# A seventh pass of the down projection in seven products, with eight chunks left plain

**Profiler page.** The page is one execution under the profiler, slowest core; times in us unless marked ns, Lnnn a source line. Parts: engine busy times, 40 slices in busy tenths (PEclk is TensorE's granted clock), DMA queues, the critical chain, the costliest instruction groups (busy, mean ns, idle before and its releaser), DMA issues.

```text
span 1680.0 us, 24319 instructions; the slowest of 8 cores (1674.9 to 1680.0 us)
## 1 busy us (share of the span) xinstructions
PE 1632.7 (97%) x7769; PEld 752.0 (45%) x7848; DVE 1051.9 (63%) x1508; ACT 582.6 (35%) x946; POOL 123.8 (7%) x238
## 2 busy tenths in 40 slices
PE   3999999999999999999999999999999999999997
PEld 1544444444444444444444444444444444444443
DVE  4876554546764676577568557756856775655357
ACT  1643777755542222221222123122222212222014
POOL 0000100000010101010101000010101010101000
PEclk7999999999999999999999999999999999999999
DMA  9752752123485436553552645264364436454964
GB/s 230 232 95 52 118 95 38 26 51 112 140 186 116 82 70 101 101 92 60 101 101 52 115 85 101 51 115 86 67 110 86 90 55 122 80 96 77 230 162 158
DMA packets 42602, 173.75 MB, mean 103 GB/s; under 512 B 4848, under 2 KB 4976, under 8 KB 37488
## 3 DMA queue, kind: packets, MB, share of 16 engines
q0 software_dynamic: 33408, 121.65, 41.7%
q1 hardware_dynamic: 9072, 50.53, 8.9%
HBM read 277.02 MB, written 16.78 MB: 175 GB/s over the span
## 4 chain that ended last, share of the span: by engine, by line
PE 88%; DVE 6%; DMA 2%; issue 2%; ACT 2%; DVEq 0%; ACTq 0%; POOL 0%; SPq 0%; POOLq 0%
PE ps L777 43%; PE ps L783 17%; PE ps L711 5%; PE ps L700 5%; PE ps L553 4%; PE ps L903 4%; PE ps L747 2%; PE ps L675 2%; PE ps L646 2%; DMA xt<-x_tiles 2%; DVE bn L954 1%; PE ps L538 1%; DVE h1t L963 1%; DVE out_tm L1440 1%; DMA wvb<-wv_pe 1%
## 5 line engine op out<-in xcount | busy, mean ns | idle before, releaser
L777 PE MATMUL ps<-h,wpair 128*128 128x512 f16 x976 | 220.6, 379 | 0.0
L777 PE MATMUL ps<-h,wrow 128*128 128x512 f16 x976 | 220.6, 379 | 0.0
L777 PE MATMUL ps<-f,wpair 128*128 128x512 f16 x976 | 220.6, 379 | 0.0
L1209 DVE TENSOR_TENSOR wrow<-wpair 128x2048 bf16<-128x2048 bf16 x61 | 74.7, 1225 | 142.6 <-PE ps L777 142.6
L1647 ACT COPY ps<-ps 128x512 f32<-128x512 f32 x109 | 62.1, 570 | 248.4 <-PE ps L783 191.5
L777 PEld LDWEIGHTS ps<-h,wrow 128*128 128x128 bf16 x976 | 95.5, 98 | 115.1
L777 PEld LDWEIGHTS ps<-f,wpair 128*128 128x128 bf16 x976 | 95.5, 98 | 115.1
L777 PEld LDWEIGHTS ps<-h,wpair 128*128 128x128 bf16 x976 | 95.5, 98 | 115.2
L507 POOL DMA_DIRECT2D wpair<-wgu_pe x128 | 68.4, 543 | 838.7 <-PE ps L777 356.3
L711 PE MATMUL ps<-wob,qyh 128*128 128x512 bf16 x500 | 118.2, 379 | 1.6 <-DVE qyh L1145 1.0
L700 PE MATMUL ps<-h1own,wqp 128*128 128x512 f16 x384 | 113.8, 379 | 2.7 <-ACT zi L1581 2.1
(11 more groups left out here) (185 smaller groups left out, 2130.4 us busy)
## 6 DMA issues: line engine op xcount, KB each, us to landing
wpair<-wgu_pe POOLq DMA_DIRECT2D x128, 512.0 KB, 7.6
wpair<-wd_pe POOLq DMA_DIRECT2D x64, 512.0 KB, 7.4
xt<-x_tiles SPq DMA_DIRECT2D x15, 1024.0 KB, 7.1
wqp<-wq_pe POOLq DMA_DIRECT2D x16, 512.0 KB, 6.2
wob<-wo_t POOLq DMA_DIRECT2D x16, 512.0 KB, 12.6
xo<-x_tiles SPq DMA_DIRECT2D x8, 1024.0 KB, 6.7
x2s<-row SPq DMA_DIRECT2D x8, 1024.0 KB, 8.9
x2r<-x2s SPq DMA_DIRECT2D x8, 1024.0 KB, 27.5
```

The source lines that it names most:

```text
L777: mm = t.matmul(bk, weights[:, c * 128:(c + 1) * 128], moving(c), start=(first and c == 0), stop=(c == 7), skip_group_check=True)
L1209: v.tensor_tensor(wrow.ap(), p.ap()[:, 1024:3072], _ap(p, 0, [[4096, 128], [3072, 2], [1, 1024]]), ALU.add).then_inc(v_p52, 1)
```

**Timings so far.**

| | us |
|---|---|
| median of three runs | 1680.82 (1680.42 to 1681.34) |
| the profiled execution, its time | 1681.56 |
| its span on the slowest core | 1680.0 |
| PE busy | 1632.7 (97%) |
| VectorE busy | 1051.9 (63%) |
| ScalarE busy | 582.6 (35%) |

**Task.**

```python
def _L0_ffn_ref(h_shard, w_gate_up, w_down):   # h [4, 2048, 2048]
    gate_up = einsum('bsh,oh->bso', h_shard, w_gate_up)   # w_gate_up [16384, 2048]
    gate, up = split(gate_up, 2, axis=-1)                 # 8192 each
    h = silu(gate) * up
    return einsum('bsi,hi->bsh', h, w_down)               # w_down [2048, 8192]

x = x + layernorm(attention(layernorm(x), Wq, Wk, Wv, Wo))
x = x + layernorm(_L0_ffn_ref(layernorm(x), w_gate_up, w_down))
```

**Modification.** Chunks 48 to 55 become a seventh pass in seven products, and `down` keeps chunks 56 to 63. The pass opens after step `g` 56, so that seven `g` steps follow it in place of fifteen. `down` loads 8 weight units in place of 16 and has 2 groups of four matmuls per bank in place of 4. The gathers, the row statistics, the normalisation and the residual keep their number, order and engine. `settle` has the same additions, two calls in each of four `g` steps in place of one in each of eight.

```diff
--- before.py
+++ after.py
@@ -143,7 +143,7 @@
 
 FU = [(0, 0), (1, 0), (2, 0), (0, 1), (1, 1), (2, 1)]
 NFU = len(FU)
-NPASS = 6
+NPASS = 7
 
 
 def sequence():
@@ -183,13 +183,13 @@
 
 def slot(j):
 
-    q, i = (j // 8, j % 8) if j < 48 else (6, j - 48)
-    return i if q == 6 else q % 2 if i == 0 else i + 1
+    q, i = divmod(j, 8)
+    return q % 2 if i == 0 else i + 1
 
 
 def freed(j):
 
-    q = min(j // 8, 6) - (2 if j % 8 == 0 and j <= 48 else 1)
+    q = j // 8 - (2 if j % 8 == 0 else 1)
     return XOF["d", q, 1, 3] + 1 if q >= 0 else 0
 
 
@@ -377,7 +377,7 @@
     ka_b1, ka_b2, ka_b3, ka_b4 = S("ka_b1"), S("ka_b2"), S("ka_b3"), S("ka_b4")
     kv_f, kv_p1, kv_p52, kv_p76, kv_seed = S("kv_f"), S("kv_p1"), S("kv_p52"), S("kv_p76"), S("kv_seed")
     kv_11, kv_22 = S("kv_11"), S("kv_22")
-    p_g, p_u, p_w, p_o = S("p_g"), S("p_u"), S("p_w"), S("p_o")
+    p_g, p_u, p_o = S("p_g"), S("p_u"), S("p_o")
     p_m4, p_m3, p_m1, p_m5, p_m2, p_m6, p_m7 = (S("p_m4"), S("p_m3"), S("p_m1"), S("p_m5"), S("p_m2"), S("p_m6"),
                                                 S("p_m7"))
     a_t, a_c, a_s1, a_g1, a_s2, a_g0 = S("a_t"), S("a_c"), S("a_s1"), S("a_g1"), S("a_s2"), S("a_g0")
@@ -398,11 +398,6 @@
         if b < 3:
             return p_u, FU.index((b, 1)) + 1
         return p_m7, XOF[e if e[0] == "g" else e[:3] + (3,)] + 1
-
-    def down_used(r):
-
-        hb, k = divmod(r, 4)
-        return p_w, hb * 3 + k + 1 if k < 3 else (hb + 1) * 8
 
     def loaded(n):
 
@@ -505,15 +500,10 @@
                     kk = 2 * e[1] + e[3]
                     src = wd[16 * (kk // 4) + 4 * (2 * e[2] + i) + kk % 4, :, :]
                 g.dma_start(out=ring(n), in_=src).then_inc(d_w[n % NRING], 16)
-        for r in range(16):
+        for r in range(8):
             n = final_unit(r)
-            if r < 8:
-                g.wait_ge(*block_used(NB - 4 + r // 2))
-            elif (r - 8) % 4 < 3:
-                g.wait_ge(p_w, (r - 8) // 4 * 3 + (r - 8) % 4 + 1)
-            else:
-                g.wait_ge(p_o, (r - 8) // 4 * 8 + 8)
-            g.dma_start(out=ring(n), in_=wd[48 + r, :, :]).then_inc(d_w[n % NRING], 16)
+            g.wait_ge(*block_used(NB - 4 + r // 2))
+            g.dma_start(out=ring(n), in_=wd[50 + 4 * (r // 2) + r % 2, :, :]).then_inc(d_w[n % NRING], 16)
 
 
     def tensor_program(t):
@@ -896,19 +886,19 @@
         m5267(NX - 1)
 
         def down(hb, k, tt, bk):
-            n = final_unit(hb * 4 + k)
+            n = final_unit(hb * 2 + k)
             for i in range(4):
                 ic = 4 * k + i
-                at = slot(48 + ic) * 1024 + tt * 128
+                at = slot(56 + ic) * 1024 + tt * 128
                 mm = t.matmul(bk, a_sb.ap()[:, at:at + 128], ring(n)[:, i * 512:(i + 1) * 512],
-                              start=(ic == 0), stop=(ic == 15), skip_group_check=True)
+                              start=(ic == 0), stop=(ic == 7), skip_group_check=True)
             return mm
 
         for hb in range(2):
-            for k in range(4):
-                t.wait_ge(*loaded(final_unit(hb * 4 + k)))
+            for k in range(2):
+                t.wait_ge(*loaded(final_unit(hb * 2 + k)))
                 if hb == 0:
-                    t.wait_ge(v_a, 126 if k == 0 else 128 if k == 3 else 96 + 8 * k + 8)
+                    t.wait_ge(v_a, 126 if k == 0 else 128)
                 for tt in range(8):
                     if k == 0 and hb == 0 and tt == 4:
                         t.wait_ge(a_g1, g_of(NX - 1) + 1)
@@ -921,17 +911,15 @@
                     elif k == 0 and hb:
                         t.wait_ge(v_of, tt + 1)
                     mm = down(hb, k, tt, DB[tt])
-                    if k == 3:
+                    if k == 1:
                         mm.then_inc(p_o, 1)
-                if k < 3:
-                    mm.then_inc(p_w, 1)
         for tt in range(8):
             for hb in (2, 3):
                 m = 2 * tt + hb - 2
                 t.wait_ge(v_of, 8 + m + 1)
-                for k in range(4):
+                for k in range(2):
                     if tt == 0:
-                        t.wait_ge(*loaded(final_unit(hb * 4 + k)))
+                        t.wait_ge(*loaded(final_unit(hb * 2 + k)))
                     mm = down(hb, k, tt, DB[m % 8])
                 mm.then_inc(p_o, 1)
 
@@ -1391,7 +1379,7 @@
             if is_g(x - 1):
                 finish_g(x - 1)
                 j = XS[x - 1][1]
-                if j < 48 and j % 8 >= 4:
+                if j < 56 and j % 8 >= 4:
                     mix_rows(j)
                 if x + 1 < NX and opens(x + 1):
                     unit4(XS[x + 1][1], 0)
@@ -1401,8 +1389,9 @@
                 finish_d(x - 1)
             if not is_g(x) and e[2] == 1 and e[3] == 0:
                 unit67(e[1], 1)
-            if is_g(x) and 50 <= e[1] < 58:
-                settle(e[1] - 50)
+            if is_g(x) and 57 <= e[1] < 61:
+                settle(2 * (e[1] - 57))
+                settle(2 * (e[1] - 57) + 1)
         finish_g(NX - 1)
 
         def gather(m, hb, tt, bk):
```

**Estimate beforehand.** TensorE bound both places before, VectorE the last half after: 48.4 us for the new pass less 28.3 from the tail (92 for 120.3) is 20 more, plus 1 for clock and loads, giving 1702 us, range 1697 to 1708.

**After the run.** Run time went up by 1.1%.

The kernel takes 1699.96 us (median of five runs). The ratio to the kernel before is 1.0113, with a 95% interval of 1.0093 to 1.0133: it is slower by 19 us. A kernel's time is the median of its executions; in some of them the cores of one or both dies showed a lower granted clock and took longer, and without these the medians are 1680.82 us before and 1699.93 after, 19.1 us apart, and at most 0.5 us lower than the ones given in the experiments. TensorE has less to do: its weight loads, one for each matmul, fell from 7848 to 7816, which are the 32 matmuls fewer (its busy time, 1632.7 us before and 1630.4 now, shows less than their 6.9 us, because 79 matmul records are missing from the trace before). All the same, the span of the slowest core grows from 1680.0 to 1698.1.

The account below looks back on a forecast made before the run.

Parts of the forecast that it names:

- The saving on TensorE, 32 matmuls or 6.9 us: Whole change on TensorE: a pass of 224 matmuls replaces 256 plain ones, saving 32 matmuls or 6.9 us.
- The new pass hides VectorE's extra work: Seventh pass: adds 224 x 0.216 = 48.4 us ahead of the plain part, with VectorE's extra work hidden as in the sixth.
- 6.56 us per tile: Last half of the plain part: VectorE sets the pace, six tiles of 6.56 us after a first of 7.85.
- The start of the last half: Plain part: VectorE drains eight second-column banks from 21.6 to 33.8 us and takes the first tile's third column by 35.3.
- One us for a lower clock and late residual loads: Tail: 1 us added for a lower clock of half idle TensorE and residual loads with less time to land.
- The way to the other side: Tail: VectorE's chain overlaps more, only TensorE's 6.9 us shows, 1674 us; faster by over 0.2% had a 3% chance.

**Why the prediction came out right, and where it was off.**

The forecast was 1702 us (1697 to 1708), slower; measured were 1699.96 us against 1680.82. It rested on the right mechanism, and two small errors of size, both upwards, make the 2 us between the two.

**Main cause.** The plain rest of the down projection is also the stage in which VectorE gathers the output, takes row statistics and adds the residual. That work per token tile stayed the same, 6.56 us on VectorE, while TensorE's fell from 6.9 to 3.46 us. So halving the plain rest shortened the tail from 120.3 to 91.1 us only, 29.2 us for 55.3 us of matmuls taken out, while the new pass put 48.35 us in front. Two runs show it from both sides: with 128 matmuls (27.7 us) added in the last half of the plain part, where every bank was computed twice, the changed kernel took 1701.07 us, barely more than 1699.96; with VectorE's residual addition alone left out, and the same matmuls and loads, it took 1682.62.

**The saving on TensorE, 32 matmuls or 6.9 us.** The forecast counted 32 matmuls fewer, and the traces show them: 7848 weight loads before and 7816 after, and a new pass of 48.35 us on all cores. In the change as it stands this saving is hidden behind VectorE. How much of it appears with less work for VectorE was measured on lightened tails: with the residual addition and half of the row statistics left out of both kernels, the changed one took 1676.46 us and the one before 1678.72, and with the statistics of one column group only the changed one took 1675.01. So the order turns, but only some 2 and 4 us of the 6.9 appear (4.9 with the lighter one on core 0, counted from the sixth pass). In the first, ScalarE's loop of 3.26 us per tile started 2.2 us late and could not make it up; in both, the way from the last normalisation to the last store became longer, on core 0 by 2.3 and 1.7 us.

**The new pass hides VectorE's extra work.** Right: on the chain that ended last it is TensorE's alone, 44.89 and 3.45 us, as the sixth pass is.

**6.56 us per tile.** The forecast took this as VectorE's pace in the last half. Right: six tiles in a row measured 6.56 us each, and this term carried the forecast. It was to be had from the trace before, from the few tiles in which VectorE was behind: two gathers, the residual and the statistics, with one wait of 0.79 us. (The forecast listed the residual at 2.36 us, the busy time of its two additions; the next operation starts after 2.28.) The Trainium skill, "VectorE: DVE Perf Modes", section "The perf-mode tier table (the rule you actually need)", puts a `tensor_tensor` in f32 in the slowest mode, 2293 ns for 2048 elements. The trace agrees: the two residual additions of 1024 elements take 2.28 us from the first one's start (1653.51) to the next operation (1655.79). So the additions kept their price with the banks always ready.

**The start of the last half, off by 1.1 us.** The forecast let VectorE take nine banks, the eight of the second column group and one of the third, at 1.47 us each, the distance between a gather and the residual addition behind it, from 21.6 us on. It put the eighth at 33.8 us, where 21.6 and eight times 1.47 make 33.4, so 0.4 us of the error is a slip in the sum. The rest is the price of a bank: in a row of gathers the distance is 1.386 us ((1624.82 - 1615.12) / 7 for the first column group, and the same in the second), 0.8 us less over nine banks. The first of them came 0.2 us later than forecast (1628.93 - 1607.17 = 21.8), so the first tile's second gather starts 34.2 us after the first plain matmul (1641.40 - 1607.17) and not 35.3. VectorE's timeline after:

```profile
1628.93 0.69 DVE L1401 TENSOR_TENSOR out_tm<-out_tm,ps 128x512 f32<-128x512 f32 x1 [2.64 <-PE ps L893]
...
1630.33 0.67 DVE L1401 TENSOR_TENSOR out_tm<-out_tm,ps 128x512 f32<-128x512 f32 x1
...
1631.72 0.67 DVE L1401 TENSOR_TENSOR out_tm<-out_tm,ps 128x512 f32<-128x512 f32 x1
```

**One us for a lower clock and late residual loads.** The forecast added it for a TensorE that is half idle. Wrong, it should have been nothing. TensorE does not alternate between work and rest in this stage: it runs ahead by eight banks at a granted clock of 1.00, waits 0.46 and 1.86 us in front of the last two, and ends 33 us before the kernel does. The clock fell only behind the last matmul (0.58 in the window from 1667 to 1682). VectorE's residual additions never waited for a load. This 1 us and the 1.1 us above are the distance from 1702 to 1699.96.

**The way to the other side.** The forecast's strongest rival was that VectorE's chain overlaps more once the banks are always ready, so that only TensorE's 6.9 us would show, 1674 us. It did not come; a tile measured 6.56 us still, with the banks always ready.

**What to carry to other kernels.**

TensorE work at the end of a kernel that covers VectorE's final work is free up to VectorE's time per tile, so moving it forward into a cheaper form costs its full new price (48.35 us here) and returns only the difference down to that floor (29.2 us here, for 55.3 us of matmuls). Before shortening such a stage, look in the trace for the tiles where the follower was catching up: their spacing is its own floor, and the change gains only as long as the leader stays above it. The Trainium skill, "Perfetto Trace Analysis", section "Optimization Strategy", says that the most contended engine can differ between regimes of one kernel; the trace agrees, with TensorE at 96% of the span and at 0.00 of 15.00 us in the window from 1667 to 1682.

**What the runs showed that was not expected.**

With VectorE lightened, two further limits lie close under TensorE's 3.46 us per tile. One is ScalarE's chain of logarithm, exponential and two normalisations with the round trip over VectorE: 3.26 us, so a loop that starts late makes up only 0.2 us per tile. The other is the output stores. With 1 MB every 3.46 us they fill the DMA engines (share 1.01, 313 GB/s), and the wait for the last of them is 3.0 to 5.8 us over the cores, where the kernel before with a lightened tail has 1.9 to 2.4. With the residual addition and all row statistics but those of the first column group left out, the last normalisation did come within 0.3 us of TensorE's pace; it was behind it that 1.7 us of the saving were lost on core 0. And a bank costs VectorE 1.39 us in a row of gathers, less than the 1.47 us in front of a residual addition.
